# Convolving the images as they came, with the norm's scale put on behind it, in an eight-core block kernel

### What is the reference?

```python
# x: (32, 96, 56, 56) f32;  gn = group norm over 32 groups of 3 channels, no gain
def L0(x, weight, bias, meta_pe):          # weight (96, 1, 56, 1), meta_pe (1, 96, 56, 1)
    x = x + meta_pe
    x_cat = concatenate([x, x[:, :, :-1, :]], axis=2)     # circular in the row direction
    return depthwise_conv(x_cat, weight) + bias           # 56 taps along the rows
def L1(x, ...):                            # tokens are the pixels, 96 channels
    xn = layernorm(x) * ln_g + ln_b
    mid = silu(xn @ fc1_w + fc1_b) @ fc2_w + fc2_b        # hidden 384
    q, k, v = heads(x @ qkv_w); q, k = q/|q|, k/|k|
    o = 0.5 * v + 1/pi * q @ (k.T @ v)                    # 8 heads of 12, over one image
    return (o/|o| + mid) @ proj_w + proj_b
x = x + L0(gn(x), ...)
x = x + L1(gn(x), ...)
```

### Which lines change?

The quads are copied into the padded ring as they came, with no scale and no offset, by the engine that a table names, and turned. The convolution is linear, so the norm's scale is put on when the result is added back (`gn_a` in place of the bias). What the norm's shift, the position term and the bias make of the convolution is one number per channel and row: GpSimd forms the products of taps and position once, VectorE sums them, and GpSimd adds the offsets to the image in place, seven pieces an image. For images 0 and 1 that is done in the opening, for 2 and 3 in slots 2 to 8. The loads, the opening, the placement in the slots and the keep counts are written anew. The second pair's convolution parts all lie in slots 1 to 4. The dummy one-column matmul ahead of each part and the two keeps ahead of the late parts are dropped. Zeroing the spare rows moves from GpSimd to VectorE and ScalarE.

```diff
-XG_RING, SCALE_AHEAD = 4, 2
+XG_RING = 3
+COPIER = {0: "APAPDDD", 1: "DPDPDPD", 2: "APAPAPA", 3: "PPPPPPA"}
+PADDED_FIRST = ("w_qkv_hi", "w_qkv_lo", "w_1_hi", "w_1_lo", "xn_hi", "xn_lo")
+PADDED_LATER = ("w_p", "w_qa", "oT")
-KEEP_FIRST, KEEP_LAST, KEEP_LATE = 16, 6, 2
-KEEP = dict(mean=4, var=3, fwd=1, conv=3, back=4)
+KEEP_FIRST, KEEP_LAST = 16, 6
+KEEP = dict(mean=3, var=3, fwd=1, back=2)
...
 def opening():
+    products = [("product", j) for j in range(PRODUCTS)]
+    steps = products[:4] + stats("in", 0)
+    steps += ahead(quads("copy", 0), quads("fwd", 0), 2) + products[4:]
+    aggr, mean, var, scale = gn_steps("in", 0)
+    second = ahead(quads("copy", 1), quads("fwd", 1), 2)
+    steps += [aggr] + second[:6] + [mean] + second[6:10] + [var] + second[10:] + [("pos",), scale, ("add", 0)]
+    parts = conv_parts(FIRST_GROUP)
+    steps += parts[:2] + stats("in", 1)[:4] + parts[2:3] + stats("in", 1)[4:] + parts[3:4]
+    aggr, mean, var, scale = gn_steps("in", 1)
+    steps += [aggr] + parts[4:5] + [mean] + parts[5:6] + [var] + parts[6:7] + [scale, ("add", 1), ("pad", PADDED_FIRST)] + parts[7:9]
+    steps += [("setup", 0)] + parts[9:10] + [("setup", 1)] + parts[10:11] + [("setup", 2)] + parts[11:] + [("setup", 3)]
+    third = ahead(quads("copy", 2), quads("fwd", 2), 2)
+    for q in range(QUADS):
+        steps += kept([("back", 0, q)]) + [("stats", "mid", 0, q - 1)] * (q > 0) + third[2 * q:2 * q + 2]
+    fourth = ahead(quads("copy", 3)[:4], quads("fwd", 3)[:3], 2)
+    aggr, mean, var, shift = gn_steps("mid", 0)
+    last = stats("in", 2)
+    steps += [("stats", "mid", 0, QUADS - 1), ("setup", 4), aggr] + third[2 * QUADS:] + last[:1] + kept([mean]) + fourth[:4] + last[1:3]
+    return steps + kept([var]) + fourth[4:] + [shift, ("keep", KEEP_LAST)] + last[3:]
...
-FILL_GAPS = (1, 4, 7, 9)
-PARTS = [
-    (conv_parts(1)[FILLING:], 0, 2),
-    (quads(["back"], 1), 1, 2),
...
+FILL_GAPS = (1, 3, 4, 7, 9, 11)      # a place is 6 * slot + the gap's index
+PARTS = [
+    (stats("in", 3), [0, 0, 1, 1, 2, 3, 3]),
+    (quads("copy", 3)[4:], [0, 2, 3]),
+    (quads("fwd", 3)[3:], [0, 2, 4, 5]),
+    (gn_steps("in", 2), [0, 1, 3, 5]),
+    ([("pad", PADDED_LATER)], [13]),
+    (gn_steps("in", 3), [14, 17, 20, 22]),
+    (quads("back", 1), [6, 8, 10, 12, 15, 18, 21]),
+    (stats("mid", 1), [7, 9, 11, 13, 16, 19, 22]),
+    (conv_parts(SECOND_GROUP), [7, 9, 11, 13, 14, 16, 19, 22, 23, 24, 26, 28]),
+    ([("add_part", 2, t) for t in range(QUADS)], [12, 14, 16, 18, 20, 22, 24]),
+    ([("add_part", 3, t) for t in range(QUADS)], [30, 33, 36, 39, 42, 45, 48]),
...
 # loads: filter rows, vecs, image 0, consts, image 1, circ in four blocks, weights, image 2,
 # and image 3 once the products, which lie in its place, are summed
...
+        def copy_quad(eng, copy, i, q):
+            loaded(eng, i)
+            wait(eng, s_fwd, xg_turned(i, q))
+            copy(xg_quad(i, q), quad(i, q)).then_inc(s_xg[xg_place(i, q)[0]], 1)
...
-                pe.matmul(dst[0:C, 0:1], ident[0:C, 0:C], ident[0:C, 0:1], start=True, stop=True)
...
+            def gn_scale(norm, i):
+                dve.tensor_scalar(level, gn_far[norm][:, i, :], gn_mv[norm][:, i, 0:1], filt_sum[:],
+                                  ALU.subtract, ALU.mult).then_inc(s_level, 1)
+                dve.tensor_scalar(level, level, gn_a[norm][:, i, :], None, ALU.mult).then_inc(s_level, 1)
+                dve.tensor_scalar(offsets[:, i, :], conv_pe[:], level, None, ALU.add).then_inc(s_offset, 1)
...
             def conv_add(i, q):
                 dve.wait_ge(s_back, quad_count(i, q))
+                if q == 0:
+                    dve.wait_ge(s_added, QUADS * (i + 1))
                 dve.scalar_tensor_tensor(out=quad_rows(i, q), in0=bank_of["back", i, q]...,
-                                         scalar=vecs[:, 4:5], in1=quad_rows(i, q), op0=ALU.add, op1=ALU.add)
+                                         scalar=gn_a["in"][:, i, :], in1=quad_rows(i, q), op0=ALU.mult, op1=ALU.add)
...
+            def add_offsets(i, t):
+                if t == 0:
+                    pool.wait_ge(s_offset, i + 1)
+                    pool.wait_ge(s_fwd, quad_count(i, QUADS - 1))
+                part = x1[:, i, PIXELS * t:PIXELS * (t + 1)].rearrange("c (h w) -> c h w", w=S)
+                nc.gpsimd.tensor_tensor(part, part, spread(offsets[:, i, n * t:n * (t + 1)], S), ALU.add).then_inc(s_added, 1)
```

More of the change, by code:

```diff
@@ L117 @@
 CONV_PARTS = C // CONV_CH
-XG_RING, SCALE_AHEAD = 4, 2
+XG_RING = 3
+FIRST_GROUP, SECOND_GROUP = 0, 1
 SECOND = 64
 CTOK = SECOND + S
+XTOK = CTOK
 COLUMNS = (0, SECOND)
+CIRC_BLOCKS = 4
+BLOCK_CH = C // CIRC_BLOCKS
+R_TAPS, R_POS = 0, 2 * S
+R_COLS = R_POS + S
+PRODUCTS = 7
 LAG_QKV, LAG_FC2, LAG_KEY, LAG_A, LAG_FOLD, LAG_QA = 1, 2, 2, 2, 3, 9
@@ L168 @@
 PIECES = [(0, 2), (2, 4), (4, 6), (6, 7)]
-GN_STEPS = ["aggr", "mean", "var", "shift"]
+GN_STEPS = {"in": ["aggr", "mean", "var", "scale"], "mid": ["aggr", "mean", "var", "shift"]}
 def gn_steps(norm, image):
-    return [(step, norm, image) for step in GN_STEPS]
+    return [(step, norm, image) for step in GN_STEPS[norm]]
 def stats(norm, image):
     return [("stats", norm, image, t) for t in range(QUADS)]
-def quads(kinds, image):
-    return [(kind, image, q) for q in range(QUADS) for kind in kinds]
@@ L185, in columns, with quads @@
[L185 to L199, removed]
+def quads(kind, image):
+    return [(kind, image, q) for q in range(QUADS)]
@@ L239 @@
[L239 to L262, removed]
@@ L267, with ahead @@
-FILL_GAPS = (1, 4, 7, 9)
-PARTS = [
-    (conv_parts(1)[FILLING:], 0, 2),
-    (quads(["back"], 1), 1, 2),
[L271 to L281, removed]
+def ahead(copies, fwds, lead):
+    steps = []
+    for q in range(len(copies) + lead):
+        steps += copies[q:q + 1] + (fwds[q - lead:q - lead + 1] if q >= lead else [])
+    return steps
@@ new lines, in opening @@
+def opening():
+    products = [("product", j) for j in range(PRODUCTS)]
[17 more added lines that the diff above has]
+    return steps + kept([var]) + fourth[4:] + [shift, ("keep", KEEP_LAST)] + last[3:]
@@ new lines @@
+FILL_GAPS = (1, 3, 4, 7, 9, 11)
[11 more added lines that the diff above has]
+    ([("add_part", 3, t) for t in range(QUADS)], [30, 33, 36, 39, 42, 45, 48]),
+    (gn_steps("mid", 1), [24, 25, 27, 28]),
+    (quads("back", 2), [30, 32, 34, 36, 38, 40, 42]),
+    (stats("mid", 2), [31, 33, 35, 37, 39, 41, 43]),
+    (gn_steps("mid", 2), [45, 47, 49, 51]),
+    (quads("back", 3), [58, 64, 70, 76, 82, 86, 90]),
+    (stats("mid", 3), [60, 66, 72, 78, 84, 88, 92]),
+    (gn_steps("mid", 3), [94, 96, 98, 100]),
+]
@@ L282 @@
+PLACED = sorted(((place, step) for steps, places in PARTS for place, step in zip(places, steps, strict=True)), key=lambda x: x[0])
 OPENING = opening()
@@ L314, in build @@
         shared = sb("shared", [128, VQ_RING + 2 * O_RING, CH * C])
-        circ = shared[0:CTOK, VQ_RING + 2 * O_RING - circ_rows:].rearrange("p r f -> p (r f)")[:, 0:C * S].rearrange("p (c h) -> p c h", c=C)
+        circ = shared[0:XTOK, VQ_RING + 2 * O_RING - circ_rows:].rearrange("p r f -> p (r f)")[:, 0:C * S].rearrange("p (c h) -> p c h", c=C)
         v_q, o_sb, o_hat = shared[0:TOK, 0:VQ_RING], shared[0:TOK, VQ_RING:VQ_RING + O_RING], shared[0:TOK, VQ_RING + O_RING:]
-        pe_c = sb("pe_c", [C, S])
-        pe_s = sb("pe_s", [C, B, S])
+        filt = sb("filt", [C, R_COLS])
+        filt_sum = sb("filt_sum", [C, 1])
+        conv_pe = sb("conv_pe", [C, S])
+        offsets = sb("offsets", [C, B, S])
         padded = {}
@@ L337, in build @@
         tokens = x1[:].rearrange("c b l -> c (b l)")
+        products = x1[:, B - 1, :].rearrange("c (b a) -> c b a", a=S)
         quad_cols, k_cols = CH * PAIR * SECOND, CH * 2 * C
-        first = sb("first", [128, max(XG_RING * quad_cols, 3 * k_cols)])
-        xg = first[0:C, 0:XG_RING * quad_cols].rearrange("p (n k r h) -> p n k r h", k=CH, r=PAIR, h=SECOND)
+        first = sb("first", [128, max(2 * XG_RING * quad_cols, 3 * k_cols)])
+        xg = first[0:C, 0:2 * XG_RING * quad_cols].rearrange("p (n k r h) -> p n k r h", k=CH, r=PAIR, h=SECOND)
         sqr = first[0:TOK, 0:k_cols].rearrange("p (k c) -> p k c", k=CH)
         kv = first[0:TOK, k_cols:3 * k_cols].rearrange("p (n k c) -> p n k c", n=2, k=CH)
-        xt = sb("xt", [CTOK, C, B * WP])
+        xt = sb("xt", [XTOK, C, B * WP])
         xs = sb("xs", [C, 2, TILE])
@@ L388, in build @@
         gn_a = {k: sb(f"gn_a_{k}", [C, B, 1]) for k in NORMS}
-        gn_b = {k: sb(f"gn_b_{k}", [C, B, 1]) for k in NORMS}
+        gn_b = sb("gn_b", [C, B, 1])
+        gn_level = sb("gn_level", [C, B, 1])
         p_tok, p_ch, p_qkv0, p_qkv1, p_hid, p_root, p_conv, p_out = [
@@ L406, in build @@
         s_store = sem("s_store")
-        s_gn_st, s_gn_mv, s_gn_mean, s_gn_far, s_gn_e, s_gn_var, s_gn_ve, s_gn_a, s_gn = [
```

(151 more changed lines are left out.)

42 lines of the change are left out of this document (15 added, 27 removed).

### Where does the old version spend its time?

The page is one execution under the profiler, slowest core; times in us unless marked ns, Lnnn a source line. Parts: engine busy times, 40 slices in busy tenths (PEclk is TensorE's granted clock), DMA queues, the critical chain, the costliest instruction groups (busy, mean ns, idle before and its releaser), DMA issues.

```text
span 368.5 us, 8019 instructions; the slowest of 8 cores (365.5 to 368.5 us)
## 1 busy us (share of the span) xinstructions
PE 336.2 (91%) x2689; PEld 264.3 (72%) x2689; DVE 291.1 (79%) x866; ACT 254.1 (69%) x549; POOL 239.8 (65%) x307
## 2 busy tenths in 40 slices
PE   7596998998998999989899997999999799998895
PEld 2463777885886777767788885888777578786752
DVE  6378477653689899998898898988788877879795
ACT  1278458634787888868888876788888588875342
POOL 9145123002278998887799977669988688897151
PEclk9758899999999999999999999999999999999999
DMA  7998300000000000000000000004000000400017
GB/s 197 224 172 182 87 2 3 2 4 2 2 1 3 0 3 1 2 0 0 4 0 3 0 3 1 2 0 133 0 3 1 3 0 0 133 1 2 0 41 222
DMA packets 3443, 13.22 MB, mean 36 GB/s; under 512 B 1244, under 2 KB 1948, under 8 KB 2716
## 3 DMA queue, kind: packets, MB, share of 16 engines
q1 hardware_dynamic: 3404, 12.72, 14.3%
HBM read 7.91 MB, written 4.82 MB: 35 GB/s over the span
## 4 chain that ended last, share of the span: by engine, by line
PE 59%; DVE 13%; POOL 10%; issue 8%; ACT 5%; DMA 2%; SPq 1%; DVEq 0%; POOLq 0%; ACTq 0%
PE p_ch L629 4%; PE p_out L846 4%; PE p_hid L748 3%; PE p_out L798 3%; PE p_hid L749 3%; PE p_hid L750 3%; PE p_out L750 3%; PE p_out L748 3%; PE p_out L749 3%; PE p_tok L770 3%; PE p_qkv L748 2%; PE p_root L702 2%; PE p_qkv L750 2%; PE p_qkv L749 2%; DMA b<-in_fc_b 2%
## 5 line engine op out<-in xcount | busy, mean ns | idle before, releaser
L518 POOL TENSOR_TENSOR hid_lo<-hid,hid_hi 128x512 fp32r<-128x512 f32 (+1 forms) x49 | 61.8, 1279 | 1.6 <-ACT hid_hi L1359 1.5
L1352 ACT ACTIVATE hid<-p_hid,b 128x512 f32<-128x512 f32 (+1 forms) x75 | 51.1, 682 | 16.8 <-PE p_hid L750 14.5
L1345 ACT ACTIVATE first<-p_qkv 128x192 f32<-128x192 f32 x98 | 32.1, 327 | 28.3 <-PE p_qkv L750 27.1
L1359 ACT CAST hid_hi<-hid 128x512 fp32r<-128x512 f32 (+1 forms) x75 | 46.4, 620 | 3.7 <-PE p_out L750 2.4
L1498 POOL TENSOR_TENSOR xn_lo<-xn,xn_hi 96x512 fp32r<-96x512 f32 (+1 forms) x25 | 31.3, 1254 | 20.0 <-ACT xn_hi L1329 19.7
L1489 POOL TENSOR_TENSOR ln_r<-ln_ve,pool_k 128x4 f32<-128x4 f32 (+1 forms) x25 | 24.9, 995 | 19.3 <-DVE ln_ve L1069 18.3
L748 PE MATMUL p_hid<-xn_lo,w_hi 128*128 128x512 f32 (+1 forms) x75 | 32.7, 436 | 0.0
L629 PE MATMUL p_ch<-idle 128*128 128x512 bf16 x89 | 30.3, 454 | 1.2 <-DVE idle L955 1.2
L748 PE MATMUL p_qkv<-w_qkv_lo,xn_hi 128*128 128x288 f32 x98 | 31.3, 319 | 0.1
L1085 DVE TENSOR_REDUCE ss<-first 128x32 f32<-128x384 f32 x49 | 26.8, 546 | 5.7 <-ACT first L1346 5.5
L1346 ACT COPY first<-p_qkv 128x192 f32<-128x192 f32 x98 | 31.1, 317 | 0.0
(11 more groups left out here) (214 smaller groups left out, 975.7 us busy)
## 6 DMA issues: line engine op xcount, KB each, us to landing
x<-in_x SPq DMA_DIRECT2D x3, 1176.0 KB, 20.3
shared<-in_circ SPq DMA_DIRECT2D x2, 1176.0 KB
out<-x SPq DMA_DIRECT2D x2, 1176.0 KB, 6.3
out<-x SPq DMA_DIRECT2D x1, 1104.0 KB, 4.8
x<-in_x SPq DMA_DIRECT2D x3, 336.0 KB, 4.4
out<-x SPq DMA_DIRECT2D x5, 192.0 KB, 3.3
hid<-in_fc_w SPq DMA_DIRECT2D x2, 144.0 KB, 5.4
const<-in_consts SPq DMA_DIRECT2D x1, 208.0 KB, 4.5
```

The costliest lines, as they stand in the source:

```text
L518: ops.tensor_tensor(hid_lo[:, m, w], hid[:, m, w], hid_hi[:, m, w].bitcast(F32), ALU.subtract).then_inc(s_hid_lo[m], 1)
L1345: nc.scalar.activation(sqr[:, k, :], src[0:TOK, 0:2 * C], ACT.Square, scale=ROOT_SCALE)
L1352: nc.scalar.activation(hid[:, m, 0:width(n)], p_hid[:, 0:width(n)], ACT.Silu, bias=b_1[:, m:m + 1]).then_inc(s_silu, 1)
L1359: nc.scalar.copy(hid_hi[:, m, 0:width(n)], hid[:, m, 0:width(n)]).then_inc(s_hid_hi, 1)
```

### How fast was the old version?

| | |
|---|---|
| profiled execution: time | 371.01 us |
| its span, slowest core | 368.5 us |
| PE busy | 336.2 us (91%) |
| DVE busy | 291.1 us (79%) |
| ACT busy | 254.1 us (69%) |
| POOL busy | 239.8 us (65%) |
| HBM read, written | 7.91 MB, 4.82 MB |
| PEclk in tenths, 40 slices | 9758899999999999999999999999999999999999 |
| DMA busy in tenths, 40 slices | 7998300000000000000000000004000000400017 |

### Did it help?

The kernel needs nearly the same time, 0.48% more.

The change makes the kernel about half a per cent slower: 373.82 us (median of 20 executions) against 371.65 us, ratio 1.0048 with a 95% interval of 1.0033 to 1.0064. The 373.65 us from which the prediction started was the median of three executions and 2 us high.

The account below looks back on a forecast made before the run. It took a serial opening to 85.53 us, then TensorE, VectorE and GpSimd all close to full from 100 us, as the bounds. 373.65 - 24 (opening) + 12 (slots) gave about 362 us, 8 times in 10 between 350 and 373.

Parts of the forecast that it names:

- GpSimd stretches the slots by 12 us; TensorE's and VectorE's new work runs beside it and is not added.: Slots 0 to 8: about 8 us of GpSimd's added work fit in holes, some 12 us lengthen the slots; other engines add nothing.
- GpSimd's own size: GpSimd's offset additions over four images: 28 pieces at 1.29 us each, 36 us in all, half in the opening.
- The opening gives 24 us.: Before the first token tile: transposes no longer wait for statistics and work is shed, so the opening ends near 61, 24 us less.
- The start of the convolution: In the opening: the first convolution part starts near 24 us, against 40.27 us before.
- The twelve parts: In the opening: twelve convolution parts end near 40 us.
- What followed: Rest of the opening: seven steps of add-back with image 2's columns plus the second norm, ending near 61 us.
- the other side: Clock low through the convolution, GpSimd and VectorE delaying each other: opening gives 10 us, slots cost 18, about 382 us; slower 0.10.

### Why the prediction of a gain was wrong

The prediction was 362 us, faster; measured were 373.82 us against 371.65 us, half a per cent slower.

**The main cause: the opening's work was moved, not removed, and it was paid in slots that were already full, once on TensorE and once on GpSimd.** Slots 0 to 9 are 22.1 us longer on the slowest cores (12.6, 27.0 and 46.1 us before; 18.1, 37.1 and 52.6 us after), more than the 15.7 us by which the opening is shorter. Slots 2 to 4 took over convolution parts and have 8.6 us more of TensorE work (34.4 us busy in 37.1; before 25.8 in 27.0). Slots 5 to 9 have 7.0 us more of GpSimd work and are 6.5 us longer. With the second pair's convolution cut to one channel in eight, slots 2 to 4 fell from 37.1 to 32.8 us; with GpSimd's offsets of images 2 and 3 cut to one column, slots 5 to 9 fell from 52.6 to 48.7 us and slots 2 to 4 stayed at 37.1 us. The kernel took 369.97 us with the first cut and 369.77 us with the second, about 4 us less each by the medians (2.9 and 4.3 us by the ratios to the kernel before). The clock does not explain it: with keep matmuls (matmuls on zeros that hold TensorE's clock up) in the opening and in slot 0, a core at 1.2 GHz for 3.4 us only took 104.4 us for slots 0 to 9, against 85.7 us before the change, and that kernel took 372.50 us. The two cuts give back some 7.6 us at an equal clock (4.3 and 3.3); that the rest is moved work too rests on the busy times, not on a run.

Step by step:

- **"GpSimd stretches the slots by 12 us; TensorE's and VectorE's new work runs beside it and is not added."** This step failed, and it is the largest. The limits do not lie in the same slots: the parts fill slots 1 to 4, where GpSimd has holes (4.3 us of its work taken out there changed nothing), and the offsets of image 3 fill slots 5 to 8, where TensorE was busy for 46.8 of 52.6 us. Limits that follow one another add up: 5.5 + 10.1 + 6.5 = 22.1 us, not 12. Some 3.4 us of them are dips of the clock (2.8 in slots 0 and 1, 0.6 in slot 8). GpSimd's own size was overrated (0.97 us a piece, not 1.29), and that did not help.
- **"The opening gives 24 us."** It gave 15.7 on the slowest cores. The start of the convolution was about right (26.2 us, said 24). The twelve parts were said to end near 40 and ended at 53.7: a bare part ran at 1.2 GHz in 1.49 to 1.75 us instead of 0.97, the weights' setup between the parts was not in the sum (1.4 to 1.5 us for each of its larger steps on that clock), and 2.95 us went by at 31.7 us in the middle of a part. No wait of the profile ends that gap and no load of the filters does (each wait for filters stands ahead of a part, and the weights, issued behind the filters, had landed by 29.7 us); the DMA engines were full then, with image 2, which landed at 35.9 us. What held TensorE there stays open. What followed was shorter than said (16 us, said 21).
- **The clock was seen, as the strongest way to the other side, and it is a part of the miss, not its main cause.** On cores 2, 4 and 7 the clock rose to 2.4 GHz at 42 to 43 us and the opening ended at 62.0 to 63.5 us, close to the 61 that were forecast; on the other five it rose at 54 to 58 us, and the opening ended at 66.4 to 68.9. Since the slowest core is the time, the late rise counts: some 6 us. But keep matmuls did not buy these back: with them ahead of quads and parts the clock of core 0 stood at 2.4 GHz from 20 to 60 us, the opening ended at 67.3 us, and the kernel took 373.44 us. A second dip, in slots 0 and 1, cost 2 to 3 us and could be bought with idle time: keeps there alone gave 370.41 us. The other side also priced the slots at 18 us, nearer to the 22.1 measured than the forecast's 12, but put them to GpSimd and VectorE holding each other up; in slots 2 to 4 VectorE was busy for 29.0 of 37.1 us and TensorE for 34.4.
- **Nothing was forecast behind slot 9.** From there to the end the changed kernel is 3.2 us shorter on the slowest core, 4.8 us on one without late dips of the clock. Slots in which an image's attention matrix is folded took 12.6 us before and 11.0 to 11.7 us after. Why was not tried.

The sum of what came: 15.7 gained, 22.1 lost, 3.2 gained is 3.2 us lost between the two profiled spans (368.5 and 371.7 us).

The Trainium skill ("TensorE: Matmul & The Clock Gate", section "What's actually happening") says that the default state is throttled and that activity releases it. The slot-0 keeps agree with that: with them the granted clock was 1.00 from 60 to 80 us, without them it was 0.50 from 74.6 to 84.8 us. The same section puts the rate down to how busy the engine has been of late. Read as the busy time of a profile, that does not hold here: TensorE was busy 10.00 of 10 us with the convolution's small matmuls and the setup at 0.50, and in the kernel before 10.00 of 10 us, with three matmuls on zeros ahead of each part, at 0.98.

### What carries over to other kernels?

Before work is moved out of a serial opening into a pipeline, ask of each target slot which engine ends it, and price the moved work on that engine in that slot; costs on different engines overlap only if they fall into the same slots. Where an engine is nearly full, what is moved onto it comes back: here TensorE was busy for 25.8 of 27.0 us in slots 2 to 4, and 8.6 us of work more made them 10.1 us longer. Only what is really dropped or what fills a proven hole is gain. When matmuls that keep the clock are taken out, reckon the work behind them at the lower clock too, and put them back first where TensorE would stand idle anyway: here that gave 3.4 us, and keeps ahead of busy stretches 0.4 us, which is within the noise.

### What did the runs show of the hardware?

- A fully busy TensorE can stay at the lower clock: the old kernel with fewer keeps was at 1.2 GHz for 58 to 65 us on end on six of its cores, through stretches with 9.92 and 10.00 us busy of 10.
- The cores of one execution part by the clock: the same program ended its opening at 62.0 us on one core and at 68.9 us on another, and the spans ran from 363.2 to 371.7 us. In the kernel before they lay within 3 us.
- The slots are reproducible to a tenth of a us: slots 2 to 4 took 37.1 us on all eight cores of the changed kernel and of the four runs that left that stretch's TensorE work alone.
- GpSimd's addition took 0.97 us a piece of 96x448 with an offset held over each row of 56 and the image contiguous, and 1.29 us in the old kernel with a row of 56 repeated for eight padded columns. These are means that a few long ones pull up; the medians are 0.93 and 1.14 us. Which of these makes the difference was not tried.
